# Later second-layer preparation and a reordered chain to the first mixing

### What is the reference?

```python
# layer 0
h = gelu(cond @ W0 + b0); h = gelu(h @ W1 + b1)
att = softmax(h @ W2 + b2)                       # 64 x 8
agg_w = einsum('bk,koi->boi', att, weight)       # 64 x 32 x 32
mixed = einsum('boi,bih->boh', agg_w, x) + (att @ bias_k)[:, :, None]
x = x + (silu(mixed @ deq(gate)) * (mixed @ deq(up))) @ deq(down)   # 512 -> 1792 -> 512
# layer 1
y = conv1d(x, weight, 9 taps, 4 groups) + (cond @ c_weight.T)[:, :, None] + fside[None, :, None]
A = einsum('bn,nri->bri', gate, lora_A); Bm = einsum('bn,nor->bor', gate, lora_B)
x = x + y @ kernel + bias + (y @ A.T) @ Bm.T + (y @ A_shared.T) @ B_shared.T
```

### Which lines change?

At the start of the kernel, the first load is divided in two, the order of the tiles ahead of the first unit is changed, the first blocks are written by VectorE in one operation with a mask (`quarter`), and the bias product of a mixing is the last of its matmuls. The convolution weights are loaded and split at unit 28. At the end, the transposes, convolutions and linear tiles come two or three steps later, lora_b's gating products stand behind the last gate unit, the linear kernel is split earlier from other buffers, the shared low-rank split is done per token block, and `ax` comes ahead of `conv` in a step.

```diff
 AHEAD = 2
-CODES_FIRST = 3
...
-LORA_A_AT, LORA_B_AT = UNITS - 11, UNITS - 6
-TURN_AT = UNITS - 8
+CONVW_AT = 2 * IT
+LORA_A_AT, LORA_B_AT = UNITS - 8, UNITS
+KERNEL_AT = UNITS - 8
+TURN_AT = UNITS - 5
...
 BACK_AT = TURN_AT + 4
-KERNEL_AT = (UNITS - 4, UNITS - 2, UNITS - 1, UNITS)
-AX_AT = UNITS + 1
-LIN_AT = UNITS + 2
+SHARED_AT = UNITS + 2
+AX_AT = UNITS + 3
+LIN_AT = UNITS + 4
...
         out.append((("lora_a", v - LORA_A_AT), "dve2"))
-    if 0 <= v - LORA_B_AT < 2:
-        out.append((("lora_b", v - LORA_B_AT), "dve2"))
+    if v == LORA_B_AT:
+        out.append((("lora_b", 1), "dve2"))
...
         out.append((("lin", *divmod(v - LIN_AT, C)), "dve2"))
+    if v >= AX_AT and (v - AX_AT) % C == 0 and (v - AX_AT) // C < TB:
+        out.append((("ax", (v - AX_AT) // C), "dve2"))
...
         out.append((("conv", v - CONV_AT), "act2"))
-    if v >= AX_AT and (v - AX_AT) % C == 0 and (v - AX_AT) // C < TB:
-        out.append((("ax", (v - AX_AT) // C), "dve2"))
...
     add("dve", "ctx")
-    codes(2)
-    add("dve", "att")
-    codes(CODES_FIRST)
+    codes(1)
+    add("att", "att")
+    codes(3 * AHEAD)
...
         add("dve", "mix", 0, c)
-        codes(1)
-    codes(3 * AHEAD)
...
         tb, it = divmod(u, IT)
+        if u == LORA_B_AT:
+            add("dve2", "lora_b", 0)
...
         def k_f(k):
-            return load[:, 0:512] if k == 0 else load[:, 1536 + 512 * k:2048 + 512 * k]
+            return load[:, (0, 512, 1536, 4608)[k]:(0, 512, 1536, 4608)[k] + 512]
...
-            sp.dma_start(acc_f[:, 0:START_W], start).then_inc(start_in, 16)
+            sp.dma_start(acc_f[:, 0:FIRST], start[:, 0:FIRST]).then_inc(first_in, 16)
+            sp.dma_start(acc_f[:, FIRST:START_W], start[:, FIRST:]).then_inc(start_in, 16)
...
             load_codes(1)
-            sp.dma_start(conv_f, conv).then_inc(conv_in, 16)
...
                     is_freed(sp, "zero", IT - 1, 1)
+                    sp.dma_start(conv_f, conv).then_inc(conv_in, 16)
...
             sp.dma_start(la_f, lora_a).then_inc(la_in, 16)
+            sp.wait_ge(conv_lo, 1)
             sp.dma_start(k_f(0), k_raw[:, 0:512]).then_inc(k_in, 16)
+            for k in range(1, PH):
+                sp.dma_start(k_f(k), k_raw[:, 512 * k:512 * (k + 1)]).then_inc(k_rest_in[k - 1], 16)
...
             sp.dma_start(lb_f, lora_b).then_inc(lb_in, 16)
-            is_filled(sp, "lora_b", 1)
-            for k in range(1, PH):
-                sp.dma_start(k_f(k), k_raw[:, 512 * k:512 * (k + 1)]).then_inc(k_rest_in[k - 1], 16)
...
                     pe.wait_ge(rows_in, 16 * (tb + 1))
+                    pe.wait_ge(blocks_ready, tb + 1)
+                for n in range(4):
+                    pe.matmul(t[:, n * P:(n + 1) * P], xrow[:, n, c * P:(c + 1) * P], blocks[:, n, :],
+                              start=(n == 0), stop=False)
+                if c == 0:
                     pe.wait_ge(ab_lo, tb + 1)
-                    pe.wait_ge(blocks_ready, tb + 1)
-                pe.matmul(t, onesr[:, :], abr[:, :], start=True, stop=False)
-                for n in range(4):
-                    last = pe.matmul(t[:, n * P:(n + 1) * P], xrow[:, n, c * P:(c + 1) * P],
-                                     blocks[:, n, :], start=False, stop=(n == 3))
-                last.then_inc(filled, 1)
+                pe.matmul(t, onesr[:, :], abr[:, :], start=False, stop=True).then_inc(filled, 1)
...
                     is_freed(pe, "lora_b", tb // 2)
-                    if tb == 0:
-                        pe.wait_ge(sh_b_lo, 1)
+                    pe.wait_ge(sh_b_lo, tb + 1)
...
                 if kind == "hid" and at[0] == 0:
-                    pe.wait_ge(start_in, 16)
+                    pe.wait_ge(first_in, 16)
...
             act.activation(soft[0:1, 3:4], blocks[0:1, 0, 0:1], ACT.Gelu).then_inc(warm, 1)
-            act.wait_ge(start_in, 16)
+            act.wait_ge(first_in, 16)
...
                 is_filled(act, name, u, 0)
-                if u == 0 and kind == 1:
-                    act.wait_ge(conv_lo, 1)
...
                 act.wait_ge(agg_ready, tb + 1)
-                if tb == 0:
-                    act.wait_ge(warm, 3)
-                if tb:
-                    act.wait_ge(filled, place[("mix", tb - 1, G - 1)] + 1)
+                act.wait_ge(filled, place[("mix", tb - 1, G - 1)] + 1)
...
                 if k == 0:
-                    is_filled(act, "up", UNITS - 5, G - 1)
+                    is_filled(act, "up", UNITS - 8, G - 1)
...
                     lora_a_hi(v - LORA_A_AT - 1)
-                if at_step(v, LORA_B_AT + 1, 2):
-                    lora_b_hi(v - LORA_B_AT - 1)
...
                     lora_down_hi(ax_step(v - 1))
+
+            def second_layer_last(v):
+
+                if v == LORA_B_AT + 1:
+                    lora_b_hi(1)
+                if at_step(v, SPLIT_AT, NQ):
+                    turned_hi(v - SPLIT_AT)
...
                     add_ctx(v - CTX_AT)
-
-            def second_layer_last(v):
-
-                if at_step(v, SPLIT_AT, NQ):
-                    turned_hi(v - SPLIT_AT)
-                if v in KERNEL_AT:
-                    kernel_hi(KERNEL_AT.index(v))
+                if at_step(v, KERNEL_AT, PH):
+                    kernel_hi(v - KERNEL_AT)
...
                                    ACT.Copy).then_inc(sh_hi, 1)
-                if v == LORA_B_AT + 4:
+                if v == SHARED_AT:
...
                     keep_down(at[0])
-                elif kind == "att":
-                    bias_hi(0)
-                    place_blocks(0)
+                    if at[0] == 0:
+                        bias_hi(0)
...
                     mixed_hi(0, at[1])
-            act.wait_ge(conv_in, 16)
-            act.activation(convw[:, 0, :], conv_f, ACT.Copy).then_inc(conv_hi, 1)
...
                 tb, it = divmod(u, IT)
+                if u == CONVW_AT:
+                    act.wait_ge(conv_in, 16)
+                    act.activation(convw[:, 0, :], conv_f, ACT.Copy).then_inc(conv_hi, 1)
...
                     silu(u - 1)
+                if u == LORA_B_AT + 1:
+                    lora_b_hi(0)
...
                     shared_a_lo()
-                if u - 1 in KERNEL_AT:
-                    kernel_lo(KERNEL_AT.index(u - 1))
+                if at_step(u, KERNEL_AT + 1, PH):
+                    kernel_lo(u - KERNEL_AT - 1)
...
                     pool.wait_ge(added, (u - LAG + 1) * POOLED)
-                    pool.wait_ge(k_lo, PH - 1 if u == UNITS else PH)
+                    pool.wait_ge(k_lo, PH)
...
-            def shared_b_lo():
+            def shared_b_lo(tb):
                 dve.wait_ge(sh_hi, 2)
-                dve.tensor_tensor(br[64:96, 1, :, :, :].rearrange("p t c m -> p t (c m)"),
-                                  shb_f.unsqueeze(1).to_broadcast([R, TB, H]),
-                                  br[64:96, 0, :, :, :].rearrange("p t c m -> p t (c m)"),
+                dve.tensor_tensor(br[64:96, 1, tb, :, :].rearrange("p c m -> p (c m)"), shb_f,
+                                  br[64:96, 0, tb, :, :].rearrange("p c m -> p (c m)"),
...
                     lora_a_lo(v - LORA_A_AT - 1)
-                if at_step(v, LORA_B_AT + 1, 2):
-                    lora_b_lo(v - LORA_B_AT - 1)
+                if v == LORA_B_AT + 1:
+                    lora_b_lo(0)
...
+                if v == LORA_B_AT + 1:
+                    lora_b_lo(1)
...
                     turn_back(v - CTX_AT)
-                if v == UNITS:
-                    shared_b_lo()
+                if at_step(v, SHARED_AT, TB):
+                    shared_b_lo(v - SHARED_AT)
...
             for (kind, *at), _ in ring[:place["gate", 0, 0]]:
-                if kind == "zero" and at[1] < 2:
+                if kind == "zero" and at[1] < 2 and at != [0, 0]:
...
                     dve.tensor_copy(att_rows[:, :, :].rearrange("p n k -> p (n k)"), bank("att")[:, 0:P])\
-                       .then_inc(freed["dve"], 1)
+                       .then_inc(freed["att"], 1)
...
                     dve.tensor_reduce(agg[:, 0:4, :], terms, AX.X, ALU.add).then_inc(agg_ready, 1)
+                    dve.wait_ge(agg_ready, 1)
+                    dve.wait_ge(warm, 3)
+                    dve.wait_ge(memsets, 1)
+                    dve.tensor_tensor(
+                        blocks[:, :, :].rearrange("p n (j o) -> p n j o", j=4),
+                        agg[:, 0:4, :].unsqueeze(2).to_broadcast([P, 4, 4, S]),
+                        kept("quarter").unsqueeze(1).unsqueeze(3).to_broadcast([P, 4, 4, S]),
+                        ALU.mult).then_inc(blocks_ready, 1)
+                    split_codes(0, 0)
...
                     mixed_lo(0, at[1])
-            dve.wait_ge(conv_hi, 1)
-            dve.tensor_tensor(convw[:, 1, :], conv_f, convw[:, 0, :], ALU.subtract).then_inc(conv_lo, 1)
...
                     select_gates()
-                if u == TURN_AT - 1:
+                if u == CONVW_AT:
+                    dve.wait_ge(conv_hi, 1)
```

(31 more changed lines are left out.)

### Where does the old version spend its time?

How to read it: one execution, slowest core, us unless ns; L and a number is a source line. 1 busy time by engine, 2 the same in 40 slices (tenths; PEclk the granted TensorE clock), 3 DMA queues, 4 the chain that set the end, 5 groups by cost and what they waited for, 6 DMA issues and landing times. The chain is left out here.

```text
span 490.7 us, 6750 instructions
## 1 busy us (share of the span) xinstructions
PE 463.7 (95%) x2037; PEld 370.7 (76%) x2037; DVE 391.3 (80%) x594; ACT 285.3 (58%) x533; POOL 340.6 (69%) x276
## 2 busy tenths in 40 slices
PE   4799999999999999999999999999999789999997
PEld 3668888878887888887788887876677567777775
DVE  3499999989999899999988999895699776262431
ACT  4567687657666766666766656655568744243210
POOL 1877897669999878999977998885478893110000
PEclk9999999999999999999999999999999979999999
DMA  8464553340000002000002000020100001011112
GB/s 324 154 214 131 166 174 102 162 171 2 1 1 1 1 1 87 0 2 0 0 3 87 33 0 1 1 86 1 65 2 0 1 1 43 22 44 43 65 43 86
DMA packets 11172, 28.45 MB, mean 58 GB/s; under 512 B 1248, under 2 KB 1504, under 8 KB 9856
## 3 DMA queue, kind: packets, MB, share of 16 engines
q1 hardware_dynamic: 10992, 27.76, 16.1%
q10 hardware_dynamic: 144, 0.26, 0.2%
HBM read 23.82 MB, written 4.19 MB: 57 GB/s over the span
## 5 line engine op out<-in xcount | busy, mean ns | idle before, releaser
L899 DVE SCALAR_TENSOR_TENSOR acc<-psum,kc,acc 128x512 f32<-128x512 f32 x336 | 235.6, 744 | 17.8 <-PE psum L422 16.0
L422 PE MATMUL psum<-mixed,wgu 128*128 128x512 f32 x896 | 246.6, 393 | 2.5 <-DVE wd L961 2.5
L422 PEld LDWEIGHTS psum<-mixed,wgu 128*128 128x128 f32 x896 | 166.1, 188 | 39.8 <-DVE wd L961 3.3
L434 PE MATMUL psum<-hid,wd 128*128 128x512 f32 x448 | 140.1, 397 | 9.8 <-POOL hid L799 9.1
L811 POOL TENSOR_TENSOR resid<-resid,part 128x512 f32<-128x512 f32 x112 | 145.0, 1294 | 2.1 <-ACT part L599 2.0
L587 ACT ACTIVATE acc<-psum,kc 128x512 f32<-128x512 f32 x112 | 77.0, 687 | 67.4 <-PE psum L422 57.1
L793 POOL TENSOR_TENSOR acc<-acc 128x512 f32<-128x512 f32 x56 | 73.9, 1320 | 53.5 <-ACT acc L577 52.2
L434 PEld LDWEIGHTS psum<-hid,wd 128*128 128x128 f32 x448 | 84.2, 190 | 31.7 <-issue 7.3
L910 DVE SCALAR_TENSOR_TENSOR resid<-psum,kc,resid 128x512 f32<-128x512 f32 x112 | 83.0, 743 | 0.0
L599 ACT ACTIVATE part<-psum,kc 128x512 f32<-128x512 f32 x112 | 76.6, 684 | 2.3 <-PE psum L434 2.3
L799 POOL TENSOR_TENSOR hid<-acc,hid 128x512 fp32r<-128x512 f32 x56 | 72.6, 1296 | 0.7 <-ACT hid L592 0.7
(11 more groups left out here) (102 smaller groups left out, 323.8 us busy)
## 6 DMA issues: line engine op xcount, KB each, us to landing
load<-codes SPq DMA_DIRECT2D x22, 256.0 KB, 3.3
resid<-codes SPq DMA_DIRECT2D x20, 256.0 KB, 3.2
load<-x_rows SPq DMA_DIRECT2D x4, 1024.0 KB, 6.0
resid<-x_phase SPq DMA_DIRECT2D x4, 1024.0 KB, 4.8
out<-part SPq DMA_DIRECT2D x16, 256.0 KB, 2.0
load<-lora_a SPq DMA_DIRECT2D x1, 1024.0 KB, 4.8
load<-k_raw SPq DMA_DIRECT2D x4, 256.0 KB, 3.6
load<-lora_b SPq DMA_DIRECT2D x1, 1024.0 KB, 4.8
```

Of the source, the lines that this page charges most:

```text
L422: last = pe.matmul(t, wgu_v[:, it, kind, g, :], mixed_v[:, tb % 2, half, g, :], start=(half == 0), stop=(half == 1))
L434: last = pe.matmul(t, wd_v[:, it, c, :], hid[:, u % HBUF, half, :], start=(half == 0), stop=(half == 1))
L899: dve.scalar_tensor_tensor(a, bank(name, u, g), sgu[:, u % IT, kind, g:g + 1], a, ALU.mult, ALU.add).then_inc(freed["dve"], 1)
```

### How long did it take before?

| what | value |
| --- | --- |
| time, median of 3 runs | 492.47 us (492.19 to 492.5) |
| profiled execution, its own time | 492.53 us |
| profiled execution, span | 490.7 us |
| TensorE busy | 463.7 us (95%) |
| VectorE busy | 391.3 us (80%) |
| GpSimd busy | 340.6 us (69%) |
| ScalarE busy | 285.3 us (58%) |

### Faster or slower?

New time over old: 1.0101, so slower.

The change made the kernel slower: 497.52 us median of 7 runs (494.32 to 499.94) against 492.38 us of 7 runs before (492.19 to 492.5), a ratio of 1.0101 with a 95% interval of 1.0075 to 1.0126. The runs after also spread over 5.6 us, where those before spread over 0.3 us. The profiled execution of after is the fastest of its seven (494.32 us, span 492.5 us), so its trace shows only a part of the loss; the mean granted clock of the seven goes from 0.990 in that one down to 0.976 in the slowest. Two single executions far above the others of their kernels, one of 524.23 us with the start alone and one of 511.81 us in the last experiment, are left out of the ratios.

The account below looks back on a forecast made before the run. TensorE was taken to bound the kernel, busy 463.7 of 490.7 us, its matmuls unchanged. 2.5 us at the start plus net 4 us in the tail made 6.5 us, so 486.0 us, 8 times in 10 between 481.5 and 490.0.

Parts of the forecast that it names:

- the exchange in the tail: Around the last gate units: 8.5 us of TensorE's waits removed against new waits of 4 to 5 us, net about 4 us.
- the start: Kernel start: smaller first load, additions and zero spreads moved; about 3 us at the first gate, counted as 2.5 us.
- new waits of 4 to 5 us: Before the first low-rank projection: three more convolutions behind the last gate leave their chain less work to hide behind.
- 8.5 us removed: Tail: sum of removable time, 2.5 us of lora_b split waits, 4.28 us before the last down projection, 1.7 us slow matmuls.
- 1.7 us as saved: Tail: eight matmuls left slow by the 4.28 us wait, 3.75 us against 2.06, would lose that slowness.
- a wait of 4.28 us before the last down projection: Tail: TensorE's wait there would be filled by lora_b's matmuls, removing 4.28 us.
- lora_b's matmuls as a filler: Tail: lora_b's matmuls would fill TensorE's wait of 4.28 us before the last down projection.
- The waits of the gates for VectorE's split of lora_b: Tail: two TensorE waits on that split, 2.5 us together, would vanish.
- The prediction's strongest way to a slower kernel: First low-rank projection waits over 10 us for the fourth convolution's chain, GpSimd swallows the start's gain: 495 us; slower overall 0.08.
- The split of the linear kernel: Tail: this split of 1.75 us would leave GpSimd's queue ahead of the last product.

Follow-up runs that it names:

- the last experiment: ScalarE's context addition moved from the head to the end of its step, against the kernel before, nothing else changed: 505.38 us, ratio 1.0263.

### Why was the prediction wrong?

It forecast 486.0 us, 6.5 us faster; the kernel took 497.52 us, 5.1 us slower. Of the 11.5 us between the two, about 8.2 us come from the place of one addition on ScalarE, about 3 us from the rest of the exchange of waits in the tail, and 0.5 us from the start.

**The main cause: the context addition at the end of ScalarE's step.** All PSUM tiles take the eight banks in turn, so a convolution's bank is needed again by the eighth tile behind it, the third up tile of the next unit. The diff moved the addition that empties this bank from the head of ScalarE's step to its end, behind the scaling of two down tiles and the splits, so it began at 356.48 us for a convolution done by about 351.2, and TensorE stood 2.85 and 2.71 us in the last two gate units. Put back at the head, with all else of the change in place, the kernel took 489.37 us, 8.2 us less. Moved to the end in the kernel before, with nothing else changed, the kernel took 504.71 us against 492.21, 12.5 us more (the median of four executions; a fifth took 511.81 us). The step that failed is the exchange in the tail: the prediction set new waits of 4 to 5 us, all behind the last gate, against 8.5 us removed, and counted 4 us gained. It read the moves of work between steps and not this move inside a step, so it had no term for waits in the gate units. With all the hunks of the tail and the start as before, the kernel lost 7.6 us (500.06 against 492.45 us).

The Trainium skill, "PSUM — Partial Sum Buffer", section "Engine vs sequencer instructions", says that the queues of ScalarE, VectorE and GpSimd are strictly first in, first out. The trace agrees: ScalarE took the addition 5.3 us after its convolution had ended, right behind the instruction ahead of it.

**With the addition put back, the tail still gained less than forecast.** The kernel then took 489.37 us; the start's hunks alone took 490.45 us. So the tail gained 1.1 us and not 4. From 335 us on, TensorE's waits sum to 10.1 us in the trace with the addition put back, and to 10.1 us in the kernel before: what was removed came back as 4.1 us before the first low-rank projection, 3.7 us at the last down projection and 1.8 us for a split product of GpSimd.

**Part of the cost is the clock, which the forecast sum counted only as a gain.** It booked 1.7 us as saved because a wait of 4.28 us before the last down projection, behind which the matmuls ran slowly, would go. But new waits brought new slow stretches. In the change's own trace the granted clock from 385 to 410 us was 0.80 on average, against 0.86 before, and the twelve matmuls of the first low-rank projection took 4.55 us against 2.93. Behind the two gate waits the clock differed between executions. In the change's profiled execution it stayed at 1.00 there. In the trace of a kernel that has the change with one of VectorE's buffers moved, and the same two waits, it was 0.81 and 0.66 on average in stretches behind them, so part of the time at 1.2 and not 2.4 GHz. The matmuls behind the first wait, up to the next unit's first gate, took 7.2 us there against 4.5, those behind the second, up to lora_b's first, 5.8 against 4.6, some 4.0 us more together. That is how 5.6 us of waits can be worth 8.2 us, and it fits the spread of 494.32 to 499.94 us with mean clocks of 0.990 to 0.976. At nearly the same clock (0.990 and 0.989) the profiled executions with the addition last and first differ by 5.7 us, close to the 5.6 us of the waits. The slower executions of the change were not traced themselves, so for them this is argued.

The Trainium skill, "TensorE: Matmul & The Clock Gate", section "HAM oscillation — how this bites in real kernels", tells of gaps in TensorE's work that bring the clock down in mid-kernel. The trace of the kernel with the buffer moved agrees: behind a wait of 2.84 us for ScalarE, shorter than the DMA waits of that section's example, a pair of matmuls took 1.22 us instead of 0.73; the change's own trace shows no fall behind 2.85 us.

**lora_b's matmuls as a filler: half right.** The prediction put two terms on their move behind the last gate unit. The waits of the gates for VectorE's split of lora_b, 2.5 us, vanished as forecast. The matmuls were also to fill the wait of 4.28 us before the last down projection. But lora_b's split has a bank to release too, needed eight tiles later by that projection, which now waited 4.0 us for it. In the change VectorE was late with the split because its second transpose back writes into lora_b's load buffer, and the wait for lora_b's last matmul stopped it for 8.8 us; with that buffer moved the wait fell to 0.6 us, but the first low-rank projection then waited 5.0 instead of 3.1 us, and the time, 495.74 us, cannot be told from the change's.

**New waits of 4 to 5 us before the first low-rank projection: about right.** It was one wait of 3.1 us in the profiled run, and 4.1 to 5.0 us in the traces of four other kernels with the same order of tiles in the tail. The prediction's strongest way to a slower kernel was also set here, over 10 us, and it was the wrong place. The split of the linear kernel, moved ahead of the last product in GpSimd's queue, was counted as free; with four of these splits in successive steps the queue has no idle time from 326 to 341 us, and one wait for its split product came to 1.8 us. No run takes the four splits out, so this cause is read from the trace and not shown by an experiment.

**The start: right.** 2.5 us were forecast, and the start alone gave 2.0 us (490.45 against 492.45). The first matmul came 0.8 us earlier (0.9 were estimated), the first gate 2.5 (about 3), and the first down projection 2.1, with GpSimd's mixing terms 1.9 us earlier (about 2). That these hold the projection fits the traces, where it starts 0.1 us behind the product that follows them, before and after.

### What carries over to other kernels?

Where PSUM banks go round in one order, count from each tile to the one that takes its bank next, and read on the engine that empties it what stands ahead of that instruction. Moving an instruction from the head to the end of an engine's step changes no work and no dependence, but it can be the largest term of a change. Taking one wait away is worth only what the next one in line leaves: a buffer moved so that VectorE need not stop cut one wait by 3.4 us and lengthened the next by 1.9.

### What did the runs show of the hardware?

The same two waits of 2.8 and 2.7 us in the midst of dense matmuls left the granted clock at 1.00 in the change's profiled execution and were followed by stretches at 0.81 and 0.66 in that of the change with one of VectorE's buffers moved, a difference of 4.0 us. A wait of under 3 us can so cost more than itself, and not in every execution.
